# VectorE's order of work in a two-stage graph kernel: keys from a group's first pair, lists in two rounds

## What was changed

In stage one VectorE runs `top_keys` at u = 0, 1, 3, 5 instead of 4 to 7, the maxima over the directly gathered rows at u = 2 and 4 instead of 2 and 3, `decode` at 6 and 7 instead of 8 and 9, the lists at 8 and 9 instead of 10 and 11. The lists hold 16 numbers instead of 24, and their third round is gone. `extra_rows`, the routes and the sums stand two pairs earlier, `count` goes from u = 0 to u = 14, `normalise` comes a group's end earlier; TensorE's and ScalarE's steps follow. In stage two, group 7's `direct_max` goes from i = 7 to 8, its `extra_rows` from 8 to 11, the steps after it by three or so; group 7's first list goes from i = 2 to 3, and group 6's `direct_max` from 2 to 1. The flags of extra rows are bfloat16.

```diff
-LIST = 24
+LIST = 16
-LATE = [... ("route", 13, (1, 2)), ("index", 14, (1, 2))]
+LATE = [... ("route", 11, (1, 2)), ("index", 12, (1, 2))]
-        has_extra = sb("has_extra", [P, GT + 1])
+        has_extra = sb("has_extra", [P, GT + 1], BF16)
# ScalarE, stage one
-                    if g >= 3 and u == 1:
-                        deviation(g - 3)
...
                     evict(g * PAIRS + u + 2)
+                    if g >= 2 and u == 15:
+                        deviation(g - 2)
             copy_codes(GROUPS * QUARTERS - 1)
-            deviation(GROUPS - 3)
# ScalarE, stage two
+                if i == 0:
+                    copy_turns(GROUPS)
                 if i == 1:
-                    copy_turns(GROUPS)
-                if i == 2:
                     save_heads(GROUPS - 3)
...
-                if i == 11:
+                if i == 14:
                     deviation(GROUPS - 1)
-                if i == 12:
                     copy_turns(GROUPS + 2)
-                if i == 13:
                     save_heads(GROUPS - 1)
                     scales(3)
...
-                    if g >= BEGUN and i == AT[g, 0] - 3:
+                    if g >= BEGUN and i == AT[g, 0] - (1 if g == BEGUN else 3):
                         spread_rho(g)
# TensorE, stage two: route(6) 2 -> 3, index 3 -> 4, spread_s(2) 4 -> 5, route(7) 8 -> 11, index 9 -> 12,
# turns 11 -> 14, heads(7) 12 -> 14, find_range 13 -> 15, spread_s(3) 14 -> 16
# VectorE, lists
-                if r < 2:
+                if r == 0:
                     for t in range(GT):
-                        a = mark(V.match_replace(dst[:, t, :], lst[:, t, 8 * r:8 * r + 8], src[:, t, :], 0.0))
+                        a = mark(V.match_replace(wide2[:, t, :], lst[:, t, 0:8], wide[:, t, :], 0.0))
                     list_mark[0] = a
-                if r == 0:
...
-                if r < 2:
                     return
# VectorE, stage one
-                        if u == 0:
-                            count(g - 1)
-                            if g >= 2:
-                                make_lists(g - 2, 2)
-                        if u == 1 and g >= 3:
-                            normalise(g - 3)
-                        if u in (2, 3) and g >= 2:
-                            direct_max(g - 2, u - 2)
-                        if 4 <= u < 8:
-                            top_keys(g - 1, u - 4)
+                        if u in (0, 1, 3, 5):
+                            top_keys(g - 1, (u + 1) // 2)
+                        if u in (2, 4) and g >= 2:
+                            direct_max(g - 2, u // 2 - 1)
+                        if u in (6, 7):
+                            decode(g - 1, u - 6)
                         if u in (8, 9):
-                            decode(g - 1, u - 8)
-                        if u in (10, 11):
-                            make_lists(g - 1, u - 10)
+                            make_lists(g - 1, u - 8)
+                        if u == 10 and g >= 2:
+                            extra_rows(g - 2)
+                        if u == 11 and g >= 2:
+                            take_route(g - 2)
+                        if u == 11:
+                            place_extras(g - 1)
                         if u == 12 and g >= 2:
-                            extra_rows(g - 2)
...
+                        if u == 13 and g >= 2:
+                            sums(g - 2)
+                        if u == (14 if g < GROUPS - 1 else 5):
+                            count(g - 1)
                         if u == 15 and g >= 2:
-                            sums(g - 2)
+                            normalise(g - 2)
# VectorE, stage two
                 if i == 0:
-                    normalise(GROUPS - 3)
-                    count(GROUPS - 1)
-                    make_lists(GROUPS - 2, 2)
                     scale_part(2)
                     top_keys(GROUPS - 1, 0)
                     top_keys(GROUPS - 1, 1)
                 if i == 1:
                     top_keys(GROUPS - 1, 2)
                     top_keys(GROUPS - 1, 3)
-                    decode(GROUPS - 1, 0)
+                    direct_max(GROUPS - 2, 0)
+                    direct_max(GROUPS - 2, 1)
                 if i == 2:
+                    decode(GROUPS - 1, 0)
                     decode(GROUPS - 1, 1)
-                    make_lists(GROUPS - 1, 0)
                     scale_part(3)
-                    direct_max(GROUPS - 2, 0)
-                    direct_max(GROUPS - 2, 1)
-                    extra_rows(GROUPS - 2)
                 if i == 3:
+                    make_lists(GROUPS - 1, 0)
+                    extra_rows(GROUPS - 2)
...
-                if i == 7:
+                if i == 8:
                     direct_max(GROUPS - 1, 0)
                     direct_max(GROUPS - 1, 1)
-                if i == 8:
+                if i == 9:
+                    scale_part(4)
+                if i == 11:
                     extra_rows(GROUPS - 1)
-                    scale_part(4)
# take_route(7) 9 -> 12, aggregate and sums 10 -> 13, normalise 11 -> 14, ranges and scale_part(5) 13 -> 15
```

More of the change, by code:

```diff
@@ L84 @@
 CHUNK_STEPS = 2
-LATE = [("turns", 2, (2, 3)), ("heads", 4, (3,)), ("route", 13, (1, 2)), ("index", 14, (1, 2))]
+LATE = [("turns", 2, (2, 3)), ("heads", 4, (3,)), ("route", 11, (1, 2)), ("index", 12, (1, 2))]
 WEIGHTS = [("turned_weights", 5), ("weight_sums", 7)]
@@ L560, in _ @@
                     load_own(GROUPS - 1)
-                if i == 11:
                     store_x1(GROUPS - 2)
-                if i == 16:
+                if i == 17:
                     store_x1(GROUPS - 1)
@@ L1020, in prefix @@
                 pe.wait_ge(extra_known, g + 1)
-                nc.tensor.matmul(bank[:, 0:GT], ones[:, :], has_extra[:, 0:GT], start=True, stop=False)
+                nc.tensor.matmul(bank[:, 0:GT], two_ones[:, :], has_extra[:, 0:GT], start=True, stop=False)
                 for t in range(GT - 2):
-                    nc.tensor.matmul(bank[:, t + 2:GT], ones[:, :], has_extra[:, t + 1:t + 2].to_broadcast([P, GT - 2 - t]),
+                    nc.tensor.matmul(bank[:, t + 2:GT], two_ones[:, :], has_extra[:, t + 1:t + 2].to_broadcast([P, GT - 2 - t]),
                                      start=False, stop=False, skip_group_check=True)
-                return nc.tensor.matmul(bank[:, 0:GT], before[:, :], has_extra[:, 1:GT + 1], start=False, stop=True)
+                return nc.tensor.matmul(bank[:, 0:GT], before_bf[:, :], has_extra[:, 1:GT + 1], start=False, stop=True)
             def route(g, bank):
@@ L1144, in _ @@
                         heads(g - 3)
-                    if u == 13 and g >= 1:
+                    if u == 11 and g >= 1:
                         late("route", g)
-                    if u == 14 and g >= 1:
+                    if u == 12 and g >= 1:
                         late("index", g)
@@ L1215, in _ @@
                     heads(GROUPS - 3)
-                if i == 2:
+                if i == 3:
                     late("route", GROUPS)
-                if i == 3:
+                if i == 4:
                     late("index", GROUPS)
-                if i == 4:
+                if i == 5:
                     spread_s(2)
@@ L1225, in _ @@
                     heads(GROUPS - 2)
-                if i == 8:
+                if i == 11:
                     late("route", GROUPS + 1)
-                if i == 9:
+                if i == 12:
                     late("index", GROUPS + 1)
-                if i == 11:
+                if i == 14:
                     late("turns", GROUPS + 2)
-                if i == 12:
                     heads(GROUPS - 1)
-                if i == 13:
+                if i == 15:
                     find_range()
-                if i == 14:
+                if i == 16:
                     spread_s(BEGUN)
@@ L1403, in count @@
             def count(g):
-                dve.wait_ge(codes_copied, (g + 1) * QUARTERS)
                 tiles = slice(g * GT, (g + 1) * GT)
@@ L1407, in count @@
                 V.tensor_reduce(rest_count[:, tiles], codes_of[g % 2][:, :, :, REST], AX.X, ALU.add)
-                V.tensor_reduce(pick_count[:, tiles], codes_of[g % 2][:, :, :, PICKS], AX.X, ALU.add)
+                V.tensor_reduce(pick_count[:, tiles], codes_of[g % 2][:, :, :, PICKS], AX.X, ALU.add).then_inc(codes_read, 1)
             def top_keys(g, t):
@@ L1412, in top_keys @@
                 rest = keys2[:, t % 2, :].rearrange("p (s c) -> p s c", c=BLOCKS)
+                if t == 0:
+                    dve.wait_ge(codes_copied, (g + 1) * QUARTERS)
                 a = mark(V.max(level[:, t, 0, 0:8], keys))
@@ L1416, in top_keys @@
                 after(b)
-                if t == GT - 1:
-                    dve.sem_inc(codes_read, 1)
                 top_mark[t] = mark(V.max(level[:, t, 0, 8:16], keys2[:, t % 2, :]))
@@ L1471, in make_lists @@
                 after(list_mark[0] if r else wide_mark[0])
```

(61 more changed lines are left out.)

## The computation

```python
# layer 0: maximum over neighbours, added to x, layer norm
masked = where(adj != 0, x[None], min);  m = max(masked, axis=1)      # zero for a row with no neighbour
x = layernorm(x + m)
# layer 1: graph attention
h = x @ W
e = leaky_relu((h @ a_src)[:, None] + (h @ a_dst)[None, :], 0.2)
att = softmax(where(valid, e, -1e9), axis=1);  L = valid.sum(axis=1)
attention = where(att >= 1e-4, att, 0) * L[:, None]                    # and zero where the row's top is small
x = layernorm(x + elu(h + attention @ h))
```

## The kernel as it stood

| | |
|---|---|
| median of 3 runs | 824.75 us |
| profiled execution: time, span | 830.31 us, 828.4 us |
| mean granted TensorE clock | 0.928 |
| busy: TensorE, VectorE, ScalarE, GpSimd | 82%, 72%, 71%, 40% |
| chain that ended last | TensorE 31%, VectorE 21%, issue 16%, GpSimd 15%, ScalarE 10%, DMA 6% |

### One profiled run, no edit

How to read it: one execution, slowest core, us unless ns; L and a number is a source line. 1 busy time by engine, 2 the same in 40 slices (tenths; PEclk the granted TensorE clock), 3 DMA queues, 4 the chain that set the end, 5 groups by cost and what they waited for, 6 DMA issues and landing times.

```text
span 828.4 us, 17405 instructions
## 1 busy us (share of the span) xinstructions
PE 681.2 (82%) x6637; PEld 524.7 (63%) x6707; DVE 598.3 (72%) x1386; ACT 585.2 (71%) x862; POOL 334.8 (40%) x306
## 2 busy tenths in 40 slices
PE   1799997998989979899776679568787989999642
PEld 0456664555656646556544679558787978999532
DVE  4465866958869768698566987255688887879672
ACT  3798876776768767786567863905798897999170
POOL 1010177577675785857827888710000000000020
PEclk9999998998999999999899779779999999999866
DMA  7999546766787647776604314102222232330030
GB/s 141 154 200 191 121 83 142 163 134 118 158 174 141 156 99 167 148 149 137 148 27 130 100 48 116 29 26 83 70 73 82 62 100 63 90 101 9 13 68 3
DMA packets 58838, 87.38 MB, mean 105 GB/s; under 512 B 7575, under 2 KB 30115, under 8 KB 58753
## 3 DMA queue, kind: packets, MB, share of 16 engines
q0 software_dynamic: 25744, 42.14, 29.5%
q1 hardware_dynamic: 33006, 44.10, 17.0%
HBM read 108.12 MB, written 21.04 MB: 156 GB/s over the span
## 4 chain that ended last, share of the span: by engine, by line
PE 31%; DVE 21%; issue 16%; POOL 15%; ACT 10%; DMA 6%; POOLq 0%; DVEq 0%; ACTq 0%
POOL G L662 13%; PE psS L995 7%; PE psR L1182 5%; DMA adj_in<-in_adj_dram 4%; DVE acc L1391 4%; DVE adj_in L1687 3%; PE psA L1182 3%; PE psA L966 3%; PE psC L1182 3%; PE psR L976 2%; ACT x_split L824 2%; PE psS L1182 2%; DVE x_split L1687 2%; DMA G<-in_x_dram,idx 2%; ACT adj_in L824 2%
## 5 line engine op out<-in xcount | busy, mean ns | idle before, releaser
L662 POOL DMA_INDIRECT G<-in_x_dram,idx x160 | 179.6, 1123 | 112.7 <-DVE idx L1483 65.6
L995 PE MATMUL psS<-hot,x_split 128*128 128x512 bf16 x698 | 196.5, 385 | 11.6 <-DVE acc L1391 6.2
L1391 DVE TENSOR_TENSOR acc<-acc,psS 128x1024 f32<-128x1024 f32 x120 | 146.9, 1224 | 56.2 <-PE psS L995 55.8
L738 ACT ACTIVATE at_home<-psA 128x1024 fp8e4<-128x1024 bf16 x128 | 132.6, 1036 | 62.6 <-PE psA L966 62.0
L745 ACT ACTIVATE hot<-psR,is_none 128x512 bf16<-128x512 f32 x256 | 166.2, 698 | 10.4 <-PE psR L976 9.1
L995 PEld LDWEIGHTS psS<-hot,x_split 128*128 128x128 bf16 x768 | 74.5, 98 | 71.5 <-DVE acc L1391 7.2
L671 POOL DMA_INDIRECT G<-in_x_dram,idx_extra x80 | 92.6, 1158 | 25.5 <-issue 23.8
L693 POOL DMA_INDIRECT adj_in<-in_adj_dram,exact_idx x4 | 3.9, 966 | 244.0 <-DVE exact_idx L1867 243.0
L966 PE MATMUL psA<-ident_bf,adj_in 128*128 128x128 bf16 x1024 | 81.3, 224 | 23.6 <-DMA adj_in<-in_adj_dram 14.9
L1010 PEld LDWEIGHTS psC<-taken_book,hot 128*128 128x128 bf16 x1024 | 61.0, 97 | 60.9 <-issue 9.1
L976 PE MATMUL psR<-at_home,first 128*128 128x512 fp8e4 x256 | 99.2, 388 | 0.1
(11 more groups left out here) (318 smaller groups left out, 1193.1 us busy)
## 6 DMA issues: line engine op xcount, KB each, us to landing
adj_in<-in_adj_dram POOLq DMA_DIRECT2D x31, 1024.0 KB, 11.3
adjT_dram<-at_home SPq DMA_DIRECT2D x32, 512.0 KB, 4.6
at_home<-adjT_dram SPq DMA_DIRECT2D x32, 384.0 KB, 3.5
at_home<-adjT_dram SPq DMA_DIRECT2D x16, 256.0 KB, 3.0
G<-in_x_dram,idx POOLq DMA_INDIRECT x160
own<-in_x_dram SPq DMA_DIRECT2D x8, 256.0 KB, 2.9
x_dram<-x1w SPq DMA_DIRECT2D x8, 256.0 KB
G<-x_dram SPq DMA_DIRECT2D x8, 256.0 KB, 3.1
```

The source lines that it names most:

```text
L662: pool.indirect_dma_start(out=G[:, k * GT + t, :], out_offset=None, in_=x, in_offset=bass.IndirectOffsetOnAxis(ap=idx[:, t, k:k + 1], axis=0),
L738: nc.scalar.copy(at[:, 2 * u:2 * u + 2, :], turn_home, saturate=True).then_inc(at_ready, 1)
L995: mm = nc.tensor.matmul(psS[:, b, s % 2 * ROWS:(s % 2 + 1) * ROWS], x_split[:, k, s, :], hot[:, n % 4, :], start=(k == 0), stop=(k == 2))
L1391: V.tensor_tensor(acc_flat, acc_flat, psS[:, b, :], ALU.max).then_inc(free[b], 1)
```

## Expected

The prediction took a loop of VectorE's row numbers, GpSimd's gathers and VectorE's maxima to bound stage one, with TensorE's floor close to it. From 824.75 us it took 24 us for stage one and 7 for stage two: 794 us, range 776 to 811.

## Measured

The kernel now needs 2.2% less time.

The changed kernel takes 808.61 us (median of 10 runs, 804.9 to 811.7); the kernel before took 826.9 us (median of 10 runs). The ratio is 0.9777, with a 95% interval of 0.9751 to 0.9804: 2.2% faster, some 18 us. One of the ten runs of the kernel before took 1683.01 us and is left out of the ratio. The profiled execution took 808.39 us, with a span of 806.5 us; that of the kernel before (830.31 us) lay 3.4 us above its median, so differences between the two profiles come out somewhat larger than those between the medians.

The account below looks back on a forecast made before the run.

Parts of the forecast that it names:

- The loop of gathers and lists binds stage one: Stage one from group 2: row numbers, gathers, maxima and the next row numbers form a 54 us loop, falling to 48.
- VectorE's half comes down to 17 to 18 us in the changed kernel: Stage one, from maxima to next row numbers on VectorE: 23.9 us before, put at 17 to 18 us after.
- Some 4 us come back in each of six groups, 24 us in all: Stage one: the shorter loop saves some 4 us in each of six groups, about 24 us.
- TensorE sets a floor of 47 us a group: Stage one: at 11.65 matmuls a microsecond, the 551 matmuls of a 52 us stretch take TensorE at least 47 us.
- The third list round and the bfloat16 flags are off the path: Stage one: the third round of lists and the bfloat16 counts lie off the loop; no saving was counted for them.
- Stage two saves 7 us because more attention parts run in the waits for group 7's rows: Stage two: up to four further attention parts run in VectorE's waits of 12.6 and 11.2 us; 7 us saved.
- The other side, a lower granted clock that pays for denser work while group 7's rows come later: Stage one keeps its pitch; group 7's rows, two or three parts later, delay parts 15 to 17: near 835 us; slower 0.07.

## Review

### Why the prediction came out right in time, and which steps of it failed

The kernel went from 826.9 to 808.6 us (ratio 0.9777, 0.9751 to 0.9804). The main cause is that VectorE writes the row numbers for the gathers two pairs sooner after the maxima over the previous gathers: in groups 2 to 6 that way shrank from between 23.2 and 24.4 us to between 20.3 and 21.6 us, and the time of a group from 53.8 to 52.1 us. Stage one became 15.9 us shorter, 8.3 of it in these groups and 7.1 in group 7. The same new order also laid more of VectorE's `decode` under GpSimd's loads and memset, where it waits. With only that memset moved, the changed kernel took 785.5 us, and stage one was 22.6 us shorter again; but the kernel before gained from the same move too, 13.4 us in stage one. With the memset moved in both kernels, the new order is worth 25.0 us in stage one. The difference between the two losses, 9.2 us, is what the collision took back.

The forecast, 794 us, was 14.6 us too low, and the measured time lies near the upper end of its range (776 to 811 us). That it lies inside owes something to luck, because the range held a loss that the prediction had not thought of. What group 7's 7.1 us consist of was not separated: in the kernel before another operation of VectorE had met the memset there (2.40 us instead of 0.29), and the granted clock rose from 0.92 to 0.97.

*The loop of gathers and lists binds stage one.* Right. GpSimd's half stayed at about 30 us from row numbers to maxima (30.2 to 31.7); when VectorE's half fell to between 15.9 and 18.2 us, as it did with the memset moved, the pitch of a group fell with it, to 48.3 us on average. The prediction had put this half at 17 to 18 us and the loop at 48. The key searches alone did not do it: the kernel before with only these and the maxima in the new places, and the lists left at pairs 10 and 11, kept its half at 23.9 us and took 822.4 us (ratio 0.9927). In it `decode` met the memset in five groups for 2 to 3 us, so how the gain divides between the place of the key searches and that of `decode` and the lists is not shown.

*VectorE's half comes down to 17 to 18 us in the changed kernel.* This step failed: it measured 20.3 to 21.6 us. The step counted the pairs and key searches left between the two points and had no term for what another engine does to VectorE's operations. One integer operation of `decode`, 0.2 us alone, took 2.8 to 4.5 us in every group from 2 on, because it waited for GpSimd, whose two adjacency loads (in groups 2 to 6) and memset stood back to back there; with the memset moved it took 0.2 us again, and the half 15.9 to 18.2 us. The kernel before already showed this in three of six groups (an operation of 2.14 us beside a memset of 2.30 us), and with `decode` two pairs earlier that overlap had to change, and the prediction did not ask which way. The Trainium skill, "SBUF — State Buffer", section "Who interferes with whom", says that VectorE and GpSimd share one pair of ports as an exclusive lock, and that `tensor_scalar` is among the operations that can contend for it. The trace agrees that the operation, a `tensor_scalar`, was blocked whole rather than slowed, since in each of the six groups it ended within 0.06 us of the memset.

*Some 4 us come back in each of six groups, 24 us in all.* The size was right for the order by itself and wrong for the changed kernel. With the memset moved in both orders, the new order brought back 4.4 us a group (22.0 us over groups 2 to 6) and 4.7 us in group 7. In the changed kernel 1.7 us a group came back (8.3 us) and 7.1 us in group 7, 15.9 us in stage one with the groups before, because the collision with GpSimd, 9.2 us more than in the old order, stood in no term of the sum. The prediction's own numbers also don't quite lead to the 4 us: a loop of 54 us that falls to 48 gives 6 us a group, and 4 comes out only against the stretch of 52 us from which it took TensorE's floor.

*TensorE sets a floor of 47 us a group.* It was not reached in the changed kernel (51.8 to 53.2 us). With the memset moved the groups took 47.3 to 49.7 us, so this bound is not contradicted; what binds there was not tried.

*The third list round and the bfloat16 flags are off the path.* Right: alone, in the old order, they gave a ratio of 0.9974 (0.9953 to 0.9996).

*Stage two saves 7 us because more attention parts run in the waits for group 7's rows.* This step isn't borne out. The stretch behind stage one did become 6.1 us shorter, but the runs give no sign that it was for this reason. With stage two's old order put back it was 370.4 us long against 370.6, and the kernel took 802.9 us. The parts did move into the waits, but group 7's row numbers came 10 us later after stage one than in the old order (33.6 against 23.4 us), and so did its extra rows. Nor is it settled that there is a gain to explain: three other kernels with the old order there (two list rounds alone, key searches alone, memset moved alone) had 373.1, 371.0 and 375.2 us in that stretch, against 376.7 in the kernel before, in one profile each.

*The other side, a lower granted clock that pays for denser work while group 7's rows come later,* came in its second half only. The mean granted clock over the span went from 0.928 to 0.938, and in group 7 from 0.92 to 0.97 (1.00 with the memset moved). Group 7's extra rows did come 4.5 us later after stage one (96.7 against 92.2 us), but the stretch behind stage one was no longer for it.

The adjacency loads, which stand right in front of the memset, hold `decode` up by themselves too: with the memset moved in the kernel before, an operation that met a load took 0.56 us instead of 0.2 and ended with it. Left open is whether the new order of stage two costs time (802.9 against 808.6 us comes from two sets of runs).

### What to carry to other kernels

When a loop across two engines binds, count what stands between its two hand-overs; work outside them cost the loop little here (the third list round and the wider flags, taken out alone, gave a ratio of 0.9974). Before one engine's steps are moved, look at what the other engines, GpSimd above all here, will be doing at the new place: a short operation with ten times its usual duration in the trace of before (2.14 us instead of 0.2) was the sign here. And fill a wait with other work only if that work doesn't delay what ends the wait.

### What the runs showed of the hardware

A VectorE operation that took 0.2 us alone took up to 4.49 us beside a chain of GpSimd instructions: it started at 192.73, while a gather was being issued (192.30 to 193.30), stood through the two DMA issues behind that (1.62 us) and through the whole memset behind them (2.30 us), and ended with it. In all six groups such an operation started while GpSimd was at work. It did not always stand through all that followed: with the memset moved in the kernel before, one that started during the first of two loads (304.79) ended with that first load. Not all operations suffer: in the changed kernel with the memset moved to 183.78, a key search ran beside it at its usual pace (its first maximum, at 184.13, took 0.48 us). In the kernel before, a float32 operation on the path to the shift was caught as `decode` was (2.40 us instead of 0.29).

The other way round, gathers on GpSimd that take 1.0 us took 3 to 4 us when they met a mask of VectorE. In the changed kernel one such pair is (timelines of VectorE and of GpSimd):

```profile
471.46 3.35 DVE L1677 SCALAR_TENSOR_TENSOR adj_in<-adj_in,at_home 128x3072 f32<-128x3072 f32 x1
```

```profile
470.42 1.00 POOL L661 DMA_INDIRECT G<-in_x_dram,idx  x1 [11.34 <-DVE idx L1476]
471.73 3.95 POOL L661 DMA_INDIRECT G<-in_x_dram,idx  x1 [0.30 <-issue]
475.98 1.00 POOL L661 DMA_INDIRECT G<-in_x_dram,idx  x1 [0.30 <-issue]
```

So masks beside group 7's gathers make its rows come later: its ten extra gathers took 15.2 us before, with one mask beside them (527.61 to 542.84), and 19.8 us in the new order, with three (511.61 to 531.43).
